# In the last four rounds of a routing loop, a small chain of VectorE work is placed beside the bulk work instead of beside the norms

## The diff under test

`place(h - 2)` is made before the bulk work of the round is run. From round 12 on, six steps of the bulk work are taken first, and then bulk work and placement take turns, one step each; the norms then find the placement used up. In rounds before 12 the order of the instructions stays as it was. Rounds 16 and 17 have no bulk work, so theirs stays too; the changed rounds are 12 to 15, with the placements of duos 10 to 13.

```diff
+EARLY_PLACED = 4
...
+            def take_steps(chain, n):
+                for _ in range(n):
+                    next(chain, None)
...
             for h in range(-1, DUOS + 2):
                 bulk = in_turn(*([apply_gate(h, a) for a in range(DUO)] if has(h) else ()),
                                *([stats_x(h + 1, a) for a in range(DUO)] if has(h + 1) else ()))
-                alternate(bulk)
+                placing = in_turn(*([place(h - 2)] if has(h - 2) else ()))
+                if h >= DUOS - EARLY_PLACED:
+                    take_steps(bulk, K_X1 // 2)
+                    alternate(bulk, placing)
+                else:
+                    alternate(bulk)
                 if has(h + 1) or has(h):
                     stats = norms(h + 1)
-                    alternate(in_turn(*([place(h - 2)] if has(h - 2) else ())), leading(stats, LEAD))
+                    alternate(placing, leading(stats, LEAD))
                     alternate(stats, *([choose(h - 1)] if has(h - 1) else ()))
                 else:
-                    alternate(*([place(h - 2)] if has(h - 2) else ()))
+                    alternate(placing)
                     alternate(*([choose(h - 1)] if has(h - 1) else ()))
```

## What the kernel has to compute

```python
x = x + conv_gate(ln_over_channels(x))        # x * sigmoid(w2 @ relu(w1 * mean(x) + b1) + b2), per pixel
t = tokens(x)                                 # 32768 tokens x 128
n = ln(t)
probs = softmax(n @ Wr + br)                  # 8 experts
top_p, top_idx = top_k(probs, 2)
weights = top_p / top_p.sum(-1)
xe = ln(n) * ln_g[e] + ln_b[e]
y[e] = gelu(xe @ W1[e] + b1[e]) @ W2[e] + b2[e]
t = t + sum over the two chosen experts of weights * y
```

## The kernel as it stood

| what | value |
|---|---|
| time, median of 3 runs | 1469.7 us (1464.27 to 1471.09) |
| the profiled execution | 1468.21 us |
| its span | 1466.1 us |
| busy share of the span: PE, DVE, ACT, POOL | 83%, 76%, 50%, 46% |
| scatters of the routing loop (L1236) | 256, 1007 ns each, 257.7 us busy, 155.7 us idle before them |
| starts of the bulk work of rounds 12, 13, 14, 15 on VectorE | 371.92, 397.51, 423.08, 448.68 us |
| first scatters of duos 10, 11, 12, 13, 14, 15 | 388.91, 415.05, 440.07, 463.64, 485.74, 508.65 us |
| first transposes of the expert loop on PE | 537.60 us |
| placement of duo 15, alone on VectorE | 496.22 to 498.84 us |

### Its profile

The page is one execution under the profiler, slowest core; times in us unless marked ns, Lnnn a source line. Parts: engine busy times, 40 slices in busy tenths (PEclk is TensorE's granted clock), DMA queues, the critical chain, the costliest instruction groups (busy, mean ns, idle before and its releaser), DMA issues.

```text
span 1466.1 us, 40998 instructions
## 1 busy us (share of the span) xinstructions
PE 1216.6 (83%) x13752; PEld 1057.6 (72%) x13753; DVE 1112.3 (76%) x2711; ACT 736.1 (50%) x1448; POOL 671.0 (46%) x592
## 2 busy tenths in 40 slices
PE   2677777777776339999999999999999999999555
PEld 1354455445454229999999999999999999999554
DVE  4788878788997628888888888888888777777443
ACT  1556665675665115555455554555554444445233
POOL 0017666666667734444444444444444444444200
PEclk6566766576675559999999999999999999999866
DMA  6233233234332112211333333321111111111499
GB/s 187 72 102 101 96 112 133 97 107 142 104 128 75 46 48 63 73 55 47 119 102 107 116 101 106 117 64 46 46 48 44 39 37 41 43 43 27 177 393 348
DMA packets 99139, 144.78 MB, mean 99 GB/s; under 512 B 17690, under 2 KB 66098, under 8 KB 99064
## 3 DMA queue, kind: packets, MB, share of 16 engines
q1 hardware_dynamic: 68856, 88.78, 19.9%
q0 software_dynamic: 17280, 34.13, 6.9%
q10 hardware_dynamic: 12928, 20.97, 3.9%
HBM read 74.21 MB, written 71.43 MB: 99 GB/s over the span
## 4 chain that ended last, share of the span: by engine, by line
PE 73%; issue 6%; ACT 6%; DMA 5%; DVE 5%; POOL 3%; SPq 1%; POOLq 0%; DVEq 0%; ACTq 0%
PE banks L610 9%; PE banks L622 9%; PE banks L621 9%; PE banks L620 9%; PE banks L611 9%; PE banks L612 9%; PE banks L534 6%; DMA arena<-expert_out 4%; PE banks L502 4%; POOL sorted_rows L1236 3%; ACT residual L721 3%; PE banks L570 2%; PE banks L495 2%; DVE residual L819 2%; PE banks L635 1%
## 5 line engine op out<-in xcount | busy, mean ns | idle before, releaser
L1245 POOL DMA_INDIRECT expert_out<-arena x284 | 386.1, 1360 | 455.1 <-DVE arena L822 406.7
L622 PE MATMUL banks<-weights,arena 128*128 x2272 | 399.9, 219 | 0.0
L621 PE MATMUL banks<-weights,arena 128*128 x2272 | 399.9, 219 | 0.0
L620 PE MATMUL banks<-weights,arena 128*128 x2272 | 399.9, 219 | 0.0
L772 ACT ACTIVATE arena<-banks 128x1024 f32<-128x1024 f32 x284 | 291.0, 1025 | 135.6 <-PE banks L612 135.1
L819 DVE TENSOR_TENSOR arena<-arena 128x1024 f16<-128x1024 f32 x284 | 348.0, 1225 | 9.8
L610 PE MATMUL banks<-arena,weights 128*128 128x256 f16 (+1 forms) x1504 | 338.4, 247 | 1.9
L611 PE MATMUL banks<-arena,weights 128*128 128x256 f16 (+1 forms) x1504 | 338.1, 247 | 0.0
L612 PE MATMUL banks<-arena,weights 128*128 128x256 f16 (+1 forms) x1504 | 338.0, 247 | 0.0
L1236 POOL DMA_INDIRECT sorted_rows<-residual x256 | 257.7, 1007 | 155.7 <-issue 94.1
L1168 DVE CAST arena<-arena 128x1024 f16<-128x1024 f32 x284 | 201.1, 708 | 135.6 <-ACT arena L772 135.6
(11 more groups left out here) (121 smaller groups left out, 1644.7 us busy)
## 6 DMA issues: line engine op xcount, KB each, us to landing
arena<-sorted_rows SPq DMA_DIRECT2D x284, 66.0 KB
residual<-in_x SPq DMA_DIRECT2D x32, 512.0 KB, 4.1
residual_copy<-residual SPq DMA_DIRECT2D x32, 512.0 KB, 5.3
residual<-residual_copy SPq DMA_DIRECT2D x32, 512.0 KB, 3.6
arena<-expert_out SPq DMA_DIRECT2D x32, 512.0 KB, 7.1
out<-arena ACTq DMA_DIRECT2D x32, 512.0 KB, 6.1
expert_out<-arena POOLq DMA_INDIRECT x284
residual<-in_L_ffn_W ACTq DMA_DIRECT2D x8, 512.0 KB, 10.2
```

What stands on the lines that cost most here:

```text
L620: pe.matmul(o, a, hi, start=False, stop=False, skip_group_check=True)
L621: pe.matmul(o, b, hi, start=False, stop=False, skip_group_check=True)
L622: return pe.matmul(o, a, lo, start=False, stop=c == FC - 1, skip_group_check=True)
L1245: pool.indirect_dma_start(tokens_dram[:, :], bass.IndirectOffsetOnAxis(ap=row_in[s][:, n, TOKEN:TOKEN + 1].bitcast(U32), axis=0), expert_o ...
```

## Expected

GpSimd's back-to-back scatters were taken to bound the routing loop's end. Round 15 starting 8 us late, at 457 us, plus 6.1, 5 and 1 us puts duo 13 at 469 us, the end 5 us later: 1474.7 us, range 1466 to 1481.

## Timing with the edit

New time over old: 1.0051, so slower.

Over 20 executions of each kernel the median rose from 1466.87 us (1456.59 to 1474.08) to 1472.36 us (1460.8 to 1478.42), by 5.5 us. The ratio of after to before is 1.0051, with a 95% interval from 1.0029 to 1.0072, so the change costs time.

What follows compares the result with a forecast made beforehand.

Steps and rivals of the forecast that it cites:

- 1 to 3 us of standing: VectorE in each changed round: stands in order for the ranks, which come after six bulk steps and one more.
- the end belongs to GpSimd: End of the routing loop: GpSimd scatters four duos back to back from 440.07 to 528.89 us; any shift moves the end.
- Duo 12 was to gain about 1 us: GpSimd's first scatter of duo 12: pulled forward by about 1 us, as its placement can end earlier.
- duo 13 was to begin at 469 us: GpSimd's scatters of duo 13: start at 469 instead of 463.64 us, from round 15's start at 457 plus 6.1, 5 and 1.
- Rounds 12, 13 and 14 were put at 2.5, 3.3 and 2.5 us more: Routing rounds 12, 13, 14: longer by these amounts through VectorE's stand and the placement's 2.6 us; norms give back about 1.5.
- The step that failed: Ranks on PE: ready 4.0 us after the bulk work starts in round 14, 6.1 us in rounds 13 and 15.
- A smaller term: Placement in the changed rounds: ends some 5 us after the ranks, with the scatter starting 1 us later.
- the sum of 5 us: Whole kernel: late rounds eat the gain and the end comes 5 us later, at 1474.7 us.
- Duo 11 was to gain 2 to 3 us: Duo 11, like duo 10, in the routing loop: gains 2 to 3 us from the earlier placement.
- ranks that are early everywhere: The faster case: early ranks and delays absorbed in waits bring 5 us at most; faster by over 0.5% had chance 0.06.
- the share of the placement's own work: VectorE's gate: the placement's 2.6 us delay its second half, and with it PE's transposes and the logits.
- no change by the half per cent bound: Verdict on the whole kernel's time: within 0.5%, chance 0.66; slower by over 0.5% had 0.28.

## Afterwards

### Why the prediction was right in its sum and wrong in some of its terms

The prediction was 1474.7 us, 5 us above a median of 1469.7 us, because VectorE would stand for ranks that come after the placement's new turn. Measured were 1472.36 us against 1466.87 us, 5.5 us more (ratio 1.0051, 1.0029 to 1.0072).

**The main cause.** The placement's first instruction needs the ranks that PE computes in the same round, and VectorE meets it seven steps into the gate, before they are ready. VectorE works in order, so the rest of the gate stands behind it, for 1.1, 1.3 and 3.4 us in rounds 12, 13 and 14 (put at 1 to 3 us), and then behind the placement's own steps. The gate is late, and PE, which waits for it, stood for 3.43 us where it stood for 0.7 us at most. The three rounds took 26.2, 29.9 and 32.0 us instead of 25.6. With the wait for the ranks alone put into every round, and the placement left beside the norms, the kernel took 1513.26 us (ratio 1.0326); with the whole change in every round it took 1509.92 us (1.0306). With the placement behind the gate instead, where the ranks are ready, the kernel with every round changed took 1468.63 us, which can't be told from no change (1.0016, 0.9994 to 1.0037), and in the four rounds the loss was gone (1464.90 us; 0.9987, 0.9964 to 1.0011).

The Trainium skill, page "PSUM — Partial Sum Buffer", section "Engine vs sequencer instructions", says that the queues of ScalarE, VectorE and GpSimd are strict FIFO; the trace agrees, with 3.38 us in which the first image's remaining gate steps stood behind the wait, though the matmuls that they need were done.

**How 1 to 3 us of standing become up to 6.** In round 14 the stand was 3.38 us. VectorE then waited 1.99 us for transposes and 1.82 us for logits, where the kernel before waited 0.73 and 0.60 us: 3.4 + 1.3 + 1.2 are 5.9 of the 6.4 us. These waits come from PE, which itself stood 3.43 us for the late gate and then ran slower. A round's lengthening doesn't follow its own stand alone: round 12, with a stand of 1.08 us, grew by 0.6 us and round 13, with 1.33 us, by 4.3 us, at a granted clock of 0.76 and of 0.61 for PE.

**Right: the end belongs to GpSimd.** It was said that from duo 12 on its scatters are back to back and that what shifts them shifts the end. The last scatter came 4.5 us later and the span ended 4.6 us later. Duo 12 was to gain about 1 us and gained 1.7, of which 0.8 is round 12's own earlier start; duo 13 was to begin at 469 us and began at 468.33 us, because the late round 15 ate the early placement. In the changed kernel the placement released duo 14's scatters too (GpSimd stood 1.15 us before them, 0.97 us behind its own work), so there the back-to-back stretch begins with duo 14.

**Wrong: the terms behind that figure.** Rounds 12, 13 and 14 were put at 2.5, 3.3 and 2.5 us more, 8.3 in all; they took 0.6, 4.3 and 6.4 us more, 11.3 in all. The step that failed took over from the kernel before which rounds have a slow PE (13 and 15). In the changed kernel the ranks were ready 4.0, 4.2, 6.2 and 4.2 us after the start of rounds 12 to 15: round 14 was the slow one, and round 15, put at 6.1 us, came 2 us faster. A smaller term was off as well: the placement was to end 5 us after the ranks and ended 4.1 us after them in rounds 14 and 15. In the start of duo 13 the errors nearly cancel: round 15 began 2.1 us later than put (459.12 against 457 us), its ranks came 1.9 us sooner and its placement 0.9 us sooner. That the figure for duo 13 came within 1 us is luck in that part, and so is how near the sum of 5 us came to the measured 5.5. Duo 11 was to gain 2 to 3 us and gained 7, since round 12 was hardly longer and the ranks of round 13 came after 4.2 us instead of 6.1. With it fell the reason given for why ranks that are early everywhere could bring 5 us at most, that GpSimd isn't free for duo 12 before 435 us: it stood for duo 12 from 429.3 us on.

**Not seen in the time: the share of the placement's own work.** Its 2.6 us in front of the gate's rest were counted as a second delay of PE, and PE is delayed by them: it waited 3.43 us for the first image's gate, but 1.78 us with the wait alone in the four rounds. On balance that didn't lengthen the rounds where the two can be compared at nearly equal stands. With the whole change in every round, rounds 10 to 14 took 142.0 us in the profiled execution, with the wait alone 142.2 us, before 128.0 us; what the norms give back when they run alone is in that balance. With the wait alone in the four rounds the kernel took 1470.94 us, a ratio of 1.0026 (0.9999 to 1.0052), and in the one execution that was profiled all stands were near 1 us. How much of the change's loss in those rounds is the wait's and how much the work's stays open.

**Too weak: "no change by the half per cent bound".** The sum of 5 us was itself a loss, and the measured interval of the ratio excludes 1, with its middle at the bound.

### What to carry to other kernels

Before a chain is moved earlier on an in-order engine, read when its first input is ready, counted from the same point of the round; if that is later than its new turn, what stands behind it pays, and so do the engines that wait for that. Here the same move, 18 steps later, cost nothing that could be measured. When an effect is about as large as the spread of the executions, put it into every round of the loop: half a per cent became three.

### What the runs showed of the hardware that was not expected

A wait of PE was followed by a slower PE. Behind a stand of 3.43 to 3.44 us for VectorE, the first eight transposes of rounds 12, 13 and 14 took 1.86 to 1.96 us, though the rank matmuls just ahead of the stand had taken 0.61 us for eight, as in the kernel before. With the wait alone in the four rounds, behind 1.78 us, the transposes took 1.27 to 1.41 us; in the kernel before, behind 0.7 us or none, 1.20 to 1.22 us. In the changed kernel sixteen logit matmuls took 3.42 us in round 14 and 2.62 us in round 12; the kernel before ran them in 3.42 us in its round 14 too, but its transposes of the first image were still fast there. The granted clock of a round, a mix of the levels 1.2 and 2.4 GHz, fell from 0.70 to 0.55 in round 14 while PE's work stayed the same. The Trainium skill, page "TensorE: Matmul & The Clock Gate", section "What's actually happening", says that the throttled state is the default and that activity releases it; the trace agrees, with the slower transposes behind each stand. How much of a round's lengthening is the clock's and how much the wait's no run separates.

With the change in every round, two kinds of round took turns from round 10 on (26 us at a granted clock of 0.76, 32 us at 0.55): where PE ran fast at a round's start, the ranks came early and VectorE stood little (1.3 us against 3.1 us). That the rounds take turns was seen; what makes one kind follow the other was not tested.
